# Adding one bank of input rows in two halves around two transposes in a recurrent kernel

**Profiler page.** The page is one execution under the profiler, slowest core; times in us unless marked ns, Lnnn a source line. Parts: engine busy times, 40 slices in busy tenths (PEclk is TensorE's granted clock), DMA queues, the critical chain, the costliest instruction groups (busy, mean ns, idle before and its releaser), DMA issues. The chain is left out here.

```text
span 2936.5 us, 47976 instructions
## 1 busy us (share of the span) xinstructions
PE 2610.8 (89%) x10918; PEld 1903.3 (65%) x10919; DVE 2164.2 (74%) x5780; ACT 1558.5 (53%) x3989; POOL 1009.5 (34%) x1017
## 2 busy tenths in 40 slices
PE   8977888888888988887888999999999999989997
PEld 6855666666666766666666666666666655555555
DVE  7746676777676776776767488777777888878887
ACT  5634444444444443444444366556566577767775
POOL 0246565665655655565554200000000000003333
PEclk9999998999999999998989999999999999999999
DMA  8656676777777776776766776577777756569996
GB/s 250 178 157 203 205 221 200 218 218 216 213 218 214 218 211 198 217 220 199 212 201 184 191 201 188 151 240 235 243 235 242 216 174 173 167 168 252 253 253 170
DMA packets 194301, 611.14 MB, mean 208 GB/s; under 512 B 41855, under 2 KB 47999, under 8 KB 164489
## 3 DMA queue, kind: packets, MB, share of 16 engines
q1 hardware_dynamic: 120607, 370.34, 42.0%
q0 software_dynamic: 73632, 240.13, 29.4%
HBM read 468.71 MB, written 141.62 MB: 208 GB/s over the span
## 5 line engine op out<-in xcount | busy, mean ns | idle before, releaser
L860 POOL DMA_INDIRECT kept<-ln_table,kept x800 | 836.7, 1046 | 554.5 <-DVE shared L1092 304.6
L1617 PE MATMUL acc<-shared,state 128*125 128x512 f32 x2244 | 798.6, 429 | 15.2 <-ACT state L1487 13.2
L901 ACT ACTIVATE shared<-kept 128x512 fp32r<-128x512 f32 x800 | 439.3, 624 | 296.0 <-remote 239.2
L954 PE MATMUL agg<-shared,onehot 128*125 128x512 f32 x1200 | 399.8, 429 | 149.9 <-DVE shared L1092 135.0
L1617 PEld LDWEIGHTS acc<-shared,state 128*125 128x125 f32 x2244 | 412.5, 189 | 157.2 <-ACT acc L1539 28.8
L1444 POOL TENSOR_TENSOR out<-h,lx 125x512 f32<-125x512 f32 x50 | 64.4, 1288 | 1095.9 <-DVE h L1973 1095.9
L954 PEld LDWEIGHTS agg<-shared,onehot 128*125 128x125 f32 x1200 | 237.2, 201 | 233.3 <-DVE shared L1092 144.3
L1617 PE MATMUL acc<-W_low,state 128*125 128x512 f32 x800 | 315.2, 394 | 0.0
L1617 PE MATMUL acc<-last_high,state 128*125 128x512 f32 x748 | 304.2, 407 | 0.0
L975 PE MATMUL gps<-Wx_high,zT_high 128*125 128x512 f32 x800 | 233.5, 415 | 62.3 <-ACT zT_high L936 62.3
L1092 DVE TENSOR_TENSOR low_part<-kept,shared 128x512 fp32r<-128x512 f32 x400 | 265.8, 695 | 8.0 <-issue 1.3
(11 more groups left out here) (247 smaller groups left out, 4501.8 us busy)
## 6 DMA issues: line engine op xcount, KB each, us to landing
xg<-total_rows SPq DMA_DIRECT2D x100, 896.0 KB
xg<-gate_rows SPq DMA_DIRECT2D x88, 896.0 KB
gate_rows<-gout SPq DMA_DIRECT2D x200, 224.0 KB
total_rows<-total SPq DMA_DIRECT2D x50, 896.0 KB
kept<-ln_table,kept POOLq DMA_INDIRECT x800
lx<-x_rows POOLq DMA_DIRECT2D x50, 250.0 KB, 7.3
out_dram<-out POOLq DMA_DIRECT2D x49, 250.0 KB, 2.8
held<-in_x_dram SPq DMA_DIRECT2D x25, 448.0 KB
```

The source lines that it names most:

```text
L860: e.indirect_dma_start(out=rows[j % RING][:, :], out_offset=None, in_=table[:, :], in_offset=bass.IndirectOffsetOnAxis(ap=ends[:, b, j, 0: ...
L901: e.activation(high[j % PARTS][:, :], rows[j % RING][:, :], ACT.Copy).then_inc(s_high, 1)
L954: m = e.matmul(sums[0:L, :], onehot[:, j % HOT_RING, :], part[j % PARTS][:, :], start=(j == 0 and part is high), stop=(part is low_part), ...
L1617: m = e.matmul(acc[n][0:L, :], stationary[:, k, :], weights[k][:, n * PAIR:(n + 1) * PAIR], start=begins, stop=(k == K - 1), skip_group_ch ...
```

**Old kernel.**

| | before |
|---|---|
| median of three runs | 2945.4 us |
| profiled execution, its own time | 2938.06 us |
| its span in the trace | 2936.5 us |
| TensorE matmuls busy in the span | 2610.8 us (89%) |
| VectorE busy | 2164.2 us (74%) |
| ScalarE busy | 1558.5 us (53%) |
| chain that ended last: share of L1651 (`add_rows`) | 3% |
| chain that ended last: share of L1639 (float32 transposes of h) | 3% |
| granted TensorE clock in every stretch of the two rounds looked at | 1.00 |

**Computes.**

```python
def step(carry, x_t):
    h_prev, c_prev = carry
    combined = jnp.concatenate((x_t, h_prev), axis=1)
    f_t = jax.nn.sigmoid(combined @ W_f + b_f)
    i_t = jax.nn.sigmoid(combined @ W_i + b_i)
    c_tilde = jnp.tanh(combined @ W_c + b_c)
    c_t = f_t * c_prev + i_t * c_tilde
    o_t = jax.nn.sigmoid(combined @ W_o + b_o)
    h_t = o_t * jnp.tanh(c_t)
    return ((h_t, c_t), h_t)
...
x = x + _L0_gnn_ref(_layernorm(x, axis=-1), edge_index, ...)
x = x + _L0_ffn_ref(_layernorm(x, axis=-1)[None], ...)[0]
```

**Modification.** In every step but the first of the rounds "change" and "final", the rows of bank 2 are added by two matmuls of 256 columns: the first stands ahead of transpose 0, the second where the one of 512 columns stood, behind transpose 1. Both have the same two waits as before.

```diff
+                    def add_half_rows(n, part):
+                        half, bank = n // 2, n % 2
+                        e.wait_ge(s_xg[q], rows_landed(r, s, q))
+                        e.wait_ge(s_o[half] if bank else s_fi[half], now - 1)
+                        of = slice(part * HALF, (part + 1) * HALF)
+                        e.matmul(acc[n][0:L, of], ident[0:L, 0:L], xg[q][0:L, half, bank, of].bitcast(F32), start=True,
+                                 stop=False, skip_group_check=True)
+
...
                         else:
+                            add_half_rows(2, 0)
                             turn_before(0)
                             turn_before(1)
-                            add_rows(2)
+                            add_half_rows(2, 1)
                             seeded(0)
                             product(0, 0)
                             product(2, 0)
```

**Forecast.** It took each step's end as set by a loop through TensorE, VectorE and ScalarE: gain about zero, cost 0.01 us per step, about 1 us in 98 steps, giving 2946 us, between 2937 and 2956 us.

**After the run.** The kernel now needs 96.0% more time.

With the change the kernel takes 5769.62 us (median of nine runs, 5763.18 to 5775.78), beside 2943.45 us before (median of ten runs, 2938.77 to 2948.81): 1.9604 times as long, 95% interval 1.9585 to 1.9624. The profiled execution has a span of 5768.0 us against 2936.5 us, so 2831.5 us have to be found.

The account below looks back on a forecast made before the run.

Parts of the forecast that it names:

- the change moves half of the 1.03 us of rows: In 98 steps, an estimated 0.5 us of bank 2's row matmul moves into TensorE's gap before transpose 0.
- The way to a slower end: Half and weight loads overfill the gap by 0.1 us, delaying transpose 0: 10 us, about 2955 us; slower by over 0.3%: 0.28.
- Gain on the path about zero: In the loop through TensorE, VectorE and ScalarE, the moved 0.5 us only widens TensorE's wait before transpose 2.
- the first two products start sooner: Behind transpose 1, the time freed on TensorE lets the first two products begin earlier; no separate size given.
- the second gap: TensorE's wait before transpose 2 for h from VectorE, idle 0.34 us before; claimed to widen by the 0.5 us.
- h came no sooner: Transpose 2 was already waiting for h, which hangs on VectorE's order, not on TensorE; gain about zero.
- It just fits: Ahead of transpose 0, the first half starts from 2455.62 and ends near 2456.2 to 2456.3; transpose 0 was loaded at 2456.36.

**Why the prediction was wrong.**

It forecast 2946 us, between 2937 and 2956, and the kernel takes 5769.62 us.

- **The step that failed: "the change moves half of the 1.03 us of rows".** It took the change for a move of the same work and never asked whether the sums stay the same. They don't. Each of the two matmuls of 256 columns carries `start=True`, and both write into one PSUM bank. The second start makes the products that follow replace what the first half put there, so input rows are lost in 98 steps, 49 in each of the two rounds. This is the main cause of the measured time: with start taken off the second half alone, order and sizes unchanged, the kernel took 2944.06 us, ratio 1.0006 (0.9994 to 1.0018) to the kernel before. With both halves in the old place, behind the first two transposes, and both starts it took 5767.24 us, and with the first half left out altogether 5774.19 us. That the first half's rows are lost whole is not shown, as the time only tells whole rounds.
- **How lost rows become time.** The recurrence runs as 125 chunks beside each other. Behind the last round the kernel compares the state at the end of each chunk with the one the next chunk began from, and repeats rounds over all 50 steps until they fit. Before, that check was made once and met. After, it was made five times, with four added rounds between: 2437.9 us, or 609.5 us each. Then the loop ran its other 246 passes, of 250, with nothing to do in them; they took about 382 of the 389.3 us by which the part behind the last check grew. The prediction had no term for this loop; its trace showed one check and no pass, and the loop stands in the source.
- **The way to a slower end that it named was another one.** It feared that the first transpose of h (transpose 0) slips by 0.1 us in 98 steps, to about 2955 us. Transpose 0 did not slip: its weight load came 0.33 us after VectorE began h, with the change and before, and the two changed rounds took 600.30 us with the change and 600.40 us before.
- **Gain on the path about zero.** This result is borne out by the kernel with start on the first half alone: 2944.06 against 2943.45 us, and 5.97 us from one step's transpose 0 to the next in both. Two of the steps behind it were off. The prediction had the first two products start sooner; the first starts no sooner, as its weight load waits, on average 0.33 us with the change and 0.26 us before, until ScalarE has put the rows into that product's bank. And the prediction put 0.5 us on the second gap, the wait of transpose 2's weight load for h; that wait went from 0.34 to 0.58 us, by 0.24 us. That h came no sooner was right: transpose 2's load stood 1.77 us behind transpose 0's in both kernels.
- **"It just fits".** This is borne out, more narrowly than thought. The prediction put some 0.1 us on the signal that the bank has been read and 0.5 to 0.6 us on the half with its load. Measured are 0.05 us and 0.69 us, and the modelled end of the half's matmuls lies at most 0.01 us ahead of transpose 0's load.

**What to carry to other kernels.**

When a matmul into one accumulator is cut in two, read the flags before the durations: a start belongs to the first matmul into a PSUM bank, and the part beside it in the same bank is then added without one. That one flag is the difference between 5769.62 and 2944.06 us here. In a kernel that checks itself and repeats until the check is met, a lost addend can show as time, so count in the trace how often the check is made, before and after. Moving work from behind a wait to ahead of it gained nothing here (2944.06 against 2943.45 us), because the wait behind it was for another engine: look at whether that engine's result comes any sooner.

**What the runs showed of the hardware.**

- A start on 256 columns of a bank reached the other 256, both ways round, as far as the times tell. A start with columns 256 to 511 cost the rows of columns 0 to 255 (5769.62 us, four added rounds); a start with columns 0 to 255 let a matmul without start on columns 256 to 511 replace old sums instead of adding to them (2944.06 us, no added round).
- Half the columns are not half the time of a record: a float32 matmul of 512 columns with the identity showed two records of 593 ns each (median), one of 256 columns two of 380 ns, both at a granted clock of 1.00; a pair took 1.03 to 1.09 us and 0.60 to 0.62 us. Two weight loads of 186 to 187 ns each came with either pair.
- A pass of the repeat loop that does nothing is not free: 246 reads of the verdict by VectorE from 5379.8 to 5762.0 us, 382.2 / 245 = 1.56 us for each pass.
